# Gated grid convolution: the column sums come out of the neighbour adds, and the output is made in three kinds of chunks

## What was changed

The add of the upper neighbour now also sums its result along the row of the partition, in an accumulator, by `tensor_tensor_reduce`; from these sums, the first and last rows and the end pixels the sum of x is made, and no pass of its own sums x. The middle third takes its upper and left neighbours in one such add, without x itself. Squares are taken about a rough mean (the shift) that the first third gives. The output comes in nine chunks of 1,024 pixels of three kinds: SEEDED (ScalarE writes x into PSUM, TensorE adds to it, ScalarE takes it out), ADDED (VectorE takes it out and adds x) and MIXED (TensorE also multiplies x; ScalarE takes it out). s is held for whole images in two buffers, x in three slots, and PSUM in three parts. ScalarE makes the scaled weights, GpSimd adds the identity. The loops over images are written out in full. The diff is cut to its core: of lines taken out only the constants are shown, and the new functions for small operands and for edges are left out where they only move.

```diff
@@ -21,40 +21,37 @@
     fp32 = mybir.dt.float32
     bf16 = mybir.dt.bfloat16
     ALU = mybir.AluOpType
     ACT = mybir.ActivationFunctionType
-    SLOTS = 4
-    CHUNKS = 6
-    ROWS = H // CHUNKS
-    CPIX = ROWS * W
-    BANK = 512
-    BANKS = CPIX // BANK
+    SLOTS = 3
     THIRDS = 3
     TPIX = PIX // THIRDS
     TROWS = H // THIRDS
-    PE_ADDS_X = (1, 3, 5)
-    SBUFS = 6
-    LEAD = 4
+    BANK = 512
+    BANKS = 2
+    CPIX = BANK * BANKS
+    KINDS = 3
+    ORDER = (0, 1, 3, 2, 6, 4, 7, 8, 5)
+    CHUNKS = len(ORDER)
+    SEEDED, ADDED, MIXED = 0, 1, 2
     K_EDGE = float(np.sqrt(1.5) - 1.0)
     K_CORNER = float(np.sqrt(4.5) - 1.5)
-    LAST_PE_ADDS_X = {IMAGES - 1: (1,)}
-    def on_act(t, k):
-        return k in (LAST_PE_ADDS_X.get(t, PE_ADDS_X) if isinstance(t, int) else PE_ADDS_X)
...
         x_ring = sb("x_ring", [CH, SLOTS * PIX])
...
             for t in range(1, SLOTS):
+                for j in (0, 1, 2):
                     sp.wait_ge(x_in[j], 16 * t)
+                    load(t, j)
+            for t in range(SLOTS, IMAGES):
+                for j in (0, 2, 1):
+                    sp.wait_ge(x_in[j], 16 * t)
+                    sp.wait_ge(out_stored[j], 16 * (t - SLOTS + 1))
+                    load(t, j)
...
+            def square(t, j):
+                act.wait_ge(x_in[j], 16 * (t + 1))
+                if j == 0:
+                    act.wait_ge(shift_ready, t + 1)
+                if t or j:
+                    act.wait_ge(squares_done, t * THIRDS + j)
+                nc.scalar.activation(junk[:, :], x_flat(t, j * TPIX, TPIX), ACT.Square, bias=of(shift, t),
+                                     accum_out=stat(t, SQUARES + j)).then_inc(squares_done, 1)
...
+                nc.scalar.activation(w_scaled[t % 2][:, :], gcn_w[:, :], ACT.Identity,
+                                     scale=of(scale, t)).then_inc(w_ready, 1)
...
+            def seed(t, q):
+                act.wait_ge(x_in[ORDER[q] // THIRDS], 16 * (t + 1))
+                if t or q:
+                    before = (t, q - KINDS) if q >= KINDS else (t - 1, q - KINDS + CHUNKS)
+                    act.wait_ge(act_took, act_takes(*before))
+                else:
+                    act.wait_ge(seeded, 1)
+                nc.scalar.activation(ps_chunk(q), x_chunk(t, q), ACT.Identity).then_inc(seeded, 1)
...
+            def take(t, q):
+                act.wait_ge(chunk_mixed, t * CHUNKS + q + 1)
...
+                nc.scalar.activation(x_chunk(t, q), ps_chunk(q), ACT.Identity, bias=of(bias, t)).then_inc(act_took, 1)
+            def store(t, j):
+                act.wait_ge(act_took, act_takes(t, (3, 8, 6)[j]))
+                if j != 1:
+                    act.wait_ge(dve_took, dve_takes(t, (1, None, 7)[j]))
+                if t:
+                    act.wait_ge(out_stored[j], 16 * t)
+                act.dma_start(out_dram[t, :, j * TPIX:(j + 1) * TPIX],
+                              x_flat(t, j * TPIX, TPIX)).then_inc(out_stored[j], 16)
+            for t in range(-2, IMAGES):
+                now, soon, later = t >= 0, 0 <= t + 1 < IMAGES, t + 2 < IMAGES
+                if now:
+                    take(t, 0)
+                    seed(t, 3)
+                if soon:
+                    square(t + 1, 1)
+                if now:
+                    take(t, 2)
+                if soon:
+                    take_moments(t + 1)
+                    square(t + 1, 2)
+                if now:
+                    take(t, 3)
+                    seed(t, 6)
+                    store(t, 0)
+                if soon:
+                    guess_rstd(t + 1)
+                if now and later:
+                    take_shift(t + 2)
+                if now:
+                    take(t, 5)
+                if soon:
+                    take_hidden(t + 1)
+                if now:
+                    take(t, 6)
+                if soon:
+                    exp_gate(t + 1)
+                    seed(t + 1, 0)
+                    scale_weights(t + 1)
+                if later:
+                    if t < 0:
+                        take_shift(t + 2)
+                    square(t + 2, 0)
+                if soon:
+                    take_bias(t + 1)
+                if now:
+                    take(t, 8)
+                    store(t, 2)
+                    store(t, 1)
...
+                pool.wait_ge(lefts_added, 2 * t + 1)
+                nc.gpsimd.tensor_tensor(s[:, 1:TROWS, 0:2], s[:, 1:TROWS, 0:2], edge[t % 2][:, 1:TROWS, :],
+                                        ALU.add).then_inc(s_ready[0], 1)
+                nc.gpsimd.tensor_copy(s[:, 0, :], top[t % 2][:, 0, :]).then_inc(s_ready[0], 1)
+                pool.wait_ge(s_ready[0], S_STEPS[0] * t + 1)
+                nc.gpsimd.tensor_tensor(s[:, 1, :], s[:, 1, :], top[t % 2][:, 1, :], ALU.add).then_inc(s_ready[0], 1)
...
+            for t in range(-1, IMAGES):
+                if t >= 0:
+                    fix_bottom(t)
+                if t + 1 < IMAGES:
+                    edges_of_x(t + 1)
+                    take_offset(t + 1)
+                    edges_of_mean(t + 1)
+                    fix_middle(t + 1)
+                if t + 2 < IMAGES:
+                    take_ends(t + 2)
+                if t + 1 < IMAGES:
+                    fix_top(t + 1)
+                    add_eye(t + 1)
...
+            def add_up(t, j):
+                dve.wait_ge(x_in[j], 16 * (t + 1))
+                if t >= 2:
+                    dve.wait_ge(chunk_mixed, (t - 2) * CHUNKS + (4, None, 8)[j])
+                first = W if j == 0 else j * TPIX
+                n = (j + 1) * TPIX - first
+                done = first_summed if j == 0 else rest_summed
+                nc.vector.tensor_tensor_reduce(out=s_flat(t, first, n), in0=x_flat(t, first, n),
+                                               in1=x_flat(t, first - W, n), scale=1.0, scalar=0.0, op0=ALU.add,
+                                               op1=ALU.add, accum_out=stat(t, j)).then_inc(done, 1)
+            def add_left(t, j):
+                row = max(j * TROWS, 1)
+                n = (j + 1) * TROWS - row
+                if j == 0:
+                    dve.wait_ge(first_summed, t + 1)
                 else:
+                    dve.wait_ge(rest_summed, 3 * t + 2)
+                cells = s_rows(t, row, n)[:, :, 1:W]
+                nc.vector.tensor_tensor(cells, cells, x_rows(t, row, n)[:, :, 0:W - 1], ALU.add).then_inc(lefts_added, 1)
+            def add_up_and_left(t):
+                dve.wait_ge(x_in[0], 16 * (t + 1))
+                dve.wait_ge(x_in[1], 16 * (t + 1))
+                if t >= 2:
+                    dve.wait_ge(chunk_mixed, (t - 1) * CHUNKS)
+                nc.vector.tensor_tensor_reduce(out=s_flat(t, TPIX, TPIX), in0=x_flat(t, TPIX - W, TPIX),
+                                               in1=x_flat(t, TPIX - 1, TPIX), scale=1.0, scalar=0.0, op0=ALU.add,
+                                               op1=ALU.add, accum_out=stat(t, 1)).then_inc(rest_summed, 1)
+            def sum_end_rows(t):
+                nc.vector.reduce_sum(stat(t, ROWS), x_rows(t, 0, H)[:, 0:H:H - 1, :],
+                                     axis=mybir.AxisListType.XY).then_inc(rest_summed, 1)
+            def take(t, q):
+                dve.wait_ge(chunk_mixed, t * CHUNKS + q + 1)
+                dve.wait_ge(bias_ready, t + 1)
+                nc.vector.scalar_tensor_tensor(out=x_chunk(t, q), in0=ps_chunk(q), scalar=of(bias, t), in1=x_chunk(t, q),
+                                               op0=ALU.add, op1=ALU.add).then_inc(dve_took, 1)
...
+            add_up(0, 0)
+            for t in range(-1, IMAGES):
+                now, soon, later = t >= 0, t + 1 < IMAGES, t + 2 < IMAGES
+                if soon:
+                    add_up_and_left(t + 1)
+                    add_up(t + 1, 2)
+                    sum_end_rows(t + 1)
+                if now:
+                    take(t, 1)
+                if t == -1:
+                    add_left(0, 0)
+                    dve.wait_ge(params_in, N_PARAMS)
+                    take_dev(0)
+                    take_var(0)
+                    refine_rstd(0)
+                    add_up(1, 0)
+                    scale_gate(0)
+                    add_left(0, 2)
+                    continue
+                if later:
+                    add_up(t + 2, 0)
+                if soon:
+                    take_dev(t + 1)
+                    take_var(t + 1)
+                take(t, 4)
+                if soon:
+                    refine_rstd(t + 1)
+                    add_left(t + 1, 0)
+                    scale_gate(t + 1)
+                take(t, 7)
+                if soon:
+                    add_left(t + 1, 2)
...
+            def mix_chunk(t, q, after):
+                k, kind = ORDER[q], q % KINDS
+                j = k // THIRDS
+                pe.wait_ge(w_ready, t + 1)
+                pe.wait_ge(s_ready[j], S_STEPS[j] * (t + 1))
```

(220 more changed lines are left out.)

341 lines of the change are left out of this document (100 added, 241 removed).

## What the kernel has to compute

```python
b, c, h, w = x.shape                      # of _gn(x)
n = h * w
y = x.mean(axis=(2, 3))
y = jax.nn.sigmoid(jax.nn.relu(y @ w_fc1.T) @ w_fc2.T)
xg = x * y[:, :, None, None]
...
deg = jax.ops.segment_sum(ones, dst, num_segments=n)
dinv = jnp.where(deg > 0, jax.lax.rsqrt(deg), 0.0)
norm = dinv[src] * dinv[dst]
xf = xg.reshape(b, c, n).transpose(0, 2, 1)
xw = xf @ gcn_w
msg = xw[:, src, :] * norm[None, :, None]
agg = jax.vmap(lambda m: jax.ops.segment_sum(m, dst, num_segments=n))(msg)
out = agg + gcn_b
...
x = x + _L0_conv_ref(_gn(x), L0_conv_w_fc1, L0_conv_w_fc2, L0_conv_gcn_w, L0_conv_gcn_b)
```

## Baseline

| | before |
|---|---|
| median of 3 runs | 822.53 us |
| the profiled execution's own time | 823.26 us |
| its span | 821.4 us |
| TensorE (PE) busy | 780.0 us, 95% |
| VectorE (DVE) busy | 740.1 us, 90% |
| ScalarE (ACT) busy | 696.4 us, 85% |
| GpSimd (POOL) busy | 515.0 us, 63% |
| moved by DMA | 302.52 MB, mean 368 GB/s |
| chain that ended last | PE 94%, DVE 2%, DMA 2%, ACT 1% |

### One profiled run, no edit

How to read it: one execution, slowest core, us unless ns; L and a number is a source line. 1 busy time by engine, 2 the same in 40 slices (tenths; PEclk the granted TensorE clock), 3 DMA queues, 4 the chain that set the end, 5 groups by cost and what they waited for, 6 DMA issues and landing times.

```text
span 821.4 us, 8936 instructions
## 1 busy us (share of the span) xinstructions
PE 780.0 (95%) x2036; PEld 361.0 (44%) x2036; DVE 740.1 (90%) x874; ACT 696.4 (85%) x627; POOL 515.0 (63%) x768
## 2 busy tenths in 40 slices
PE   0489999999999999999999999999999999999997
PEld 0234444444444444444444444444444444444443
DVE  6889999999898889899888989888989888999997
ACT  1799998999899999899998999899999999999620
POOL 0455766576766677676667676667676667767651
PEclk9999999999999999999999999999999999999999
DMA  8969999999999999999999999999999999996547
GB/s 360 428 271 338 397 375 390 391 390 375 397 371 370 387 397 397 366 375 399 391 395 402 382 392 357 402 387 370 407 409 382 391 381 393 390 379 259 230 173 288
DMA packets 28961, 302.52 MB, mean 368 GB/s; under 512 B 3344, under 2 KB 3984, under 8 KB 4752
## 3 DMA queue, kind: packets, MB, share of 16 engines
q1 hardware_dynamic: 14688, 151.33, 49.7%
q10 hardware_dynamic: 14256, 151.00, 43.9%
HBM read 151.32 MB, written 150.99 MB: 368 GB/s over the span
## 4 chain that ended last, share of the span: by engine, by line
PE 94%; DVE 2%; DMA 2%; ACT 1%; issue 1%; SPq 0%; DVEq 0%
PE ps L563 62%; PE ps L566 29%; DMA x_ring<-in_x 2%; DVE sums L477 1%; ACT junk_xx L228 1%; PE ps_gate L539 1%; PE ps_gate L543 1%; PE ps_mean L527 1%; PE ps_gate L534 0%; PE ps_gate L547 0%; ACT junk_x L214 0%; DVE s_buf L397 0%; DVE x_ring L424 0%; DVE s_buf L401 0%; SPq L181 0%
## 5 line engine op out<-in xcount | busy, mean ns | idle before, releaser
L563 PE MATMUL ps<-s_buf,w_scaled 128*128 128x512 f32 x1152 | 562.1, 607 | 0.0
L563 PEld LDWEIGHTS ps<-s_buf,w_scaled 128*128 128x128 f32 x1152 | 204.6, 191 | 208.3 <-issue 208.0
L566 PE MATMUL ps<-x_ring,w_plus_eye 128*128 128x512 f32 x564 | 288.8, 594 | 0.0
L228 ACT ACTIVATE junk_xx<-x_ring,moments 128x3072 bf16<-128x3072 f32 x96 | 273.9, 2853 | 2.1
L214 ACT ACTIVATE junk_x<-x_ring 128x3072 bf16<-128x3072 f32 x90 | 248.7, 2763 | 21.6 <-ACT x_ring L270 20.2
L424 DVE SCALAR_TENSOR_TENSOR x_ring<-ps,bias,x_ring 128x1536 f32<-128x1536 f32 x98 | 177.7, 1813 | 4.9 <-PE ps L563 4.3
L401 DVE TENSOR_TENSOR s_buf<-x_ring 128x1536 f32<-128x1536 f32 (+1 forms) x98 | 170.4, 1738 | 0.0
L566 PEld LDWEIGHTS ps<-x_ring,w_plus_eye 128*128 128x128 f32 x564 | 107.4, 191 | 135.4 <-issue 135.4
L411 DVE TENSOR_TENSOR s_buf<-s_buf,x_ring 128x1520 f32<-128x1520 f32 (+1 forms) x98 | 166.5, 1699 | 0.1
L270 ACT ACTIVATE x_ring<-ps,bias 128x1536 f32<-128x1536 f32 x94 | 143.3, 1525 | 27.0 <-PE ps L566 26.4
L397 DVE TENSOR_TENSOR s_buf<-x_ring 128x1520 f32<-128x1520 f32 x94 | 163.8, 1743 | 0.0
(11 more groups left out here) (44 smaller groups left out, 376.2 us busy)
## 6 DMA issues: line engine op xcount, KB each, us to landing
x_ring<-in_x SPq DMA_DIRECT2D x96, 1536.0 KB, 10.0
out<-x_ring ACTq DMA_DIRECT2D x93, 1536.0 KB, 8.7
out<-x_ring ACTq DMA_DIRECT2D x6, 768.0 KB, 3.3
fc<-in_fc SPq DMA_DIRECT2D x2, 64.0 KB, 11.1
gcn_w<-in_gcn_w SPq DMA_DIRECT2D x1, 64.0 KB, 12.2
eye<-in_eye SPq DMA_DIRECT2D x1, 64.0 KB, 11.8
mean_mix<-in_mean_mix SPq DMA_DIRECT2D x1, 64.0 KB, 11.6
gcn_b<-in_gcn_b SPq DMA_DIRECT2D x1, 0.5 KB, 11.8
```

The source lines that it names most:

```text
L228: nc.scalar.activation(junk_xx[:, :], x_flat(u, j * TPIX, TPIX), ACT.Square, bias=column(moments, u, 1), accum_out=column(squares, u, THIR ...
L563: last = nc.tensor.matmul(bank, w_scaled[u % 2][:, :], s_buf[k % SBUFS][:, b * BANK:(b + 1) * BANK], start=True, stop=not on_act(t, k))
L566: last = nc.tensor.matmul(bank, w_plus_eye[u % 2][:, :], x_flat(u, k * CPIX + b * BANK, BANK), start=False, stop=True)
```

## Timing with the edit

Run time went up by 7.8%.

The changed kernel takes 886.68 us, the median of four runs (883.38 to 891.72), against 822.51: a ratio of 1.078 (95% interval 1.0758 to 1.0805). The profiled execution took 889.68 us and has a span of 887.9 us.

The account below looks back on a forecast made before the run. The prediction took VectorE's 22.8 us of work per image as the bound, with transfers at 22.5 to 24.2 us close by, and chose 23.4 us per image: 32 x 23.4 + 44 = 793 us, range 776 to 818.

Parts of the forecast that it names:

- the sizes of the work: Work per image: VectorE 22.8 us, with each summing add about 3.45 us; TensorE 21.8 us; ScalarE about 20 us.
- a slower add: VectorE's summing add at half a plain add's rate: 10 us more per image, about 1,100 us; slower overall given 0.17.
- VectorE takes over: VectorE replaces TensorE as the pace: 22.8 us of work per image, against TensorE's 21.8 and ScalarE's about 20.
- three slots for x in place of four leave little slack: Loads of x: transfers, 22.5 to 24.2 us per image, give back much of TensorE's gain; interval taken as 23.4 us.

## Looking back

### Why the prediction was wrong

The prediction was 793 us, 776 to 818, and faster; the kernel takes 886.7 us.

The whole miss lies in the time per image: 26.3 us on average from bias to bias in the profiled execution (816 us over 31 intervals) in place of 23.4, and 32 times the difference is 94 us.

**The main cause: a ring of waits between VectorE and TensorE, with the clock behind it.** In the middle of its third chunk TensorE waits for the last sum of the next image, which VectorE has done 20.9 us after it began its turn; VectorE's next add waits for TensorE's fourth chunk, 4.1 us after that sum, because s has two whole-image buffers. One turn is 25.06 us, longer than the 24.4 us of an image before, though VectorE idles about 3.5 us in it and TensorE 2.8. In sixteen of 31 turns TensorE's granted clock falls to its lower level soon after that pause, and the turn takes 26.8 us; sixteen times 1.7 us are 27 us. Two edits of order (the small product that waits for the sums put behind the fourth chunk, and GpSimd's end-pixel subtraction put to where its load has landed) bring 851.3 us; the second of them alone leaves 885.1, the first alone 913. So with the late load out of the way, the ring and its clock hold 34 of the 64 us.

**A second limit stands at almost the same height.** With both edits an image takes 25.07 us on average, as long as a turn of the ring with the clock up. So, as an estimate, most of what opening the ring gave back (34 us) is what the lower clock had cost (27); 58 us of the distance to the forecast of 793 are still there. In that run VectorE waits for loads, 49.9 us in all between 200 and 700 us. The queue of loads stands behind stores that have to free a slot while the DMA engines drop to shares of 0.68 and 0.80, and VectorE waits later, when they are full. That speaks for the three slots, together with the transfer rate (377 GB/s at a mean share of 0.95, against 390 at 0.99 before); how much each holds is not settled, since no run had four slots.

**Where the loss against the kernel before lies.** Between the bias of the first and of the last image lie 761 us before, 816 after and 777 with both edits, in the profiled executions (889.7 us for the changed kernel, 849.7 with both edits). So of the 66 us between the spans, 39 go with the two edits, 16 stay in the intervals, 1 lies before the first bias, and 10 come after the last (21.6 us before, 31.8 in both others). For the last image, the kernel before uses fewer products with x and stores in sixths; the changed kernel treats it as any other. Its TensorE ends 22.4 us after the last bias in place of 16.0, and the span 9.4 us after that in place of 5.6.

**Right: the sizes of the work.** The summing add was taken as 3.45 us and measures 3.38 to 3.47; VectorE was put at 22.8 us per image (the terms listed add up to 22.65) and is busy for 21.7 (693.0 / 32). TensorE was put at 21.8 us and is busy for 22.2 in a turn with the clock up; with the ring open, every second image does come at 22.3 us.

**Right to hold unlikely: a slower add.** The prediction named an accumulating add at half rate as the strongest way to a slower kernel, at 1,100 us. The kernel is slower, but not by that way: the add runs at the rate of a plain one, and in the other form (scalar_tensor_tensor with an accumulator) too, 3.38 us, and the kernel then takes 887.1 us. A rule of the Trainium skill bears on it: Vector Engine (DVE) Microarchitecture Reference, section "Points that are easy to get wrong", says of that form that two SBUF sources that are not bf16 halve throughput; this case's trace does not agree, with 3,379 ns for 3,072 float32 elements against 3,319 for a plain add of 3,040 in the same run.

**The step that failed: "VectorE takes over", 23.4 us per image from the longest busy time.** It holds only where no engine waits for another that waits for it. The prediction took the busiest engine's work, a little raised for transfers, as the time of an image; the wait of one engine for another was put at nothing. The diff showed both ends of the ring: the product of the sums listed at (2, 0) in TensorE's order, and add_up's wait on the fourth chunk. The prediction's own prices between these two points, 22.8 us of VectorE less one evacuation of 1.2, then eight matmul records of 0.44, make 25.1 us and not 23.4, and so a slower kernel; 25.06 was measured, and 26.8 where the clock fell.

**The second step that was too light: "three slots for x in place of four leave little slack".** Together with the transfers it was put into the interval as about half a microsecond (23.4 against VectorE's 22.8); with the ring open and the subtraction out of the way the interval is 25.07. With the ring open and nothing else changed, the kernel took 913 us: the wait for a late load sat in GpSimd's queue ahead of corrections that TensorE needed, and stopped TensorE for 8.2 us on average in every second image.

### What to carry to other kernels

Before taking the longest busy time as the pace, follow each wait through the in-order queues until it comes back to the engine it began with, and add up the turn: here it was 25.06 us with no engine busy for more than 22.2 of them. Put a small instruction that waits for another engine where its operand has long been ready, and keep a wait for a load from standing in a queue ahead of work that a busy engine needs. After one limit is removed, look at the trace again before judging the removal: opening the ring alone made this kernel slower.

### What was not expected of the hardware

A TensorE pause of 2.8 us cost no more than itself in one image and 1.7 us more in another, by the granted clock (1.00 against 0.67 in the 4 us that follow). With the pause filled by products into unused columns, 22 of 31 intervals were 25.05 to 25.24 us and none 26.8.

GpSimd's instructions that overlap VectorE's adds of two SBUF tensors last until about the end of the add: a one-element operation (L371) took 3.27 us in place of 0.19, a correction 3.44 in place of 0.32. It is so for the plain add of the kernel before too, where a one-element operation (L330) has a median of 3.42 us; the one at 412.60 us lasts through two adds of 1.73 us, one right behind the other. The Trainium skill, SBUF — State Buffer, section "Who interferes with whom", says that a VectorE instruction with two SBUF inputs contends with a GpSimd instruction that reads SBUF; the traces agree, in all three forms of the add (plain, tensor_tensor_reduce, and scalar_tensor_tensor with an accumulator, where L371 took 3.24 us).
